# The first loads of a fused adapter, attention and MLP kernel, shared between two queues with a role read each

**Trace summary.** The page is one execution under the profiler, slowest core; times in us unless marked ns, Lnnn a source line. Parts: engine busy times, 40 slices in busy tenths (PEclk is TensorE's granted clock), DMA queues, the critical chain, the costliest instruction groups (busy, mean ns, idle before and its releaser), DMA issues.

```text
span 185.3 us, 3099 instructions
## 1 busy us (share of the span) xinstructions
PE 177.8 (96%) x1085; PEld 157.1 (85%) x1085; DVE 102.3 (55%) x255; ACT 99.3 (54%) x200; POOL 51.7 (28%) x67
## 2 busy tenths in 40 slices
PE   5899999999999999999999999999999999999972
PEld 4679999998888888888888889888999999999651
DVE  1249779855666476445212377344751035656794
ACT  3156979497947667375134265336347164375240
POOL 2221075978403898000020000301020002103541
PEclk9999999999999999999999999999999999999998
DMA  5599321257306279200000000000000000000033
GB/s 170 132 302 346 100 79 76 78 154 176 107 8 214 65 158 283 74 0 0 0 0 0 0 4 0 2 0 0 7 0 4 0 0 4 0 0 0 4 111 115
DMA packets 7823, 12.84 MB, mean 69 GB/s; under 512 B 1136, under 2 KB 2176, under 8 KB 7808
## 3 DMA queue, kind: packets, MB, share of 16 engines
q1 hardware_dynamic: 7664, 12.38, 22.2%
q10 hardware_dynamic: 144, 0.26, 0.4%
HBM read 11.59 MB, written 1.05 MB: 68 GB/s over the span
## 4 chain that ended last, share of the span: by engine, by line
PE 87%; DVE 5%; SPq 3%; issue 1%; DMA 1%; ACT 1%; DVEq 0%; ACTq 0%
PE ring L1134 52%; PE acc L1362 12%; PE acc L1385 11%; PE ring L1224 2%; PE ring L1173 2%; PE ring L1229 2%; SPq L657 2%; PE ring L1256 2%; PE ring L1239 2%; DVE res L1099 1%; DVE bn L943 1%; DMA gb<-in_expert_rows 1%; DVE res L1118 1%; PE acc L1347 1%; PE ring L1243 1%
## 5 line engine op out<-in xcount | busy, mean ns | idle before, releaser
L1134 PE MATMUL ring<-attn,w 128*128 128x512 f32 (+1 forms) x240 | 48.4, 348 | 0.0
L746 ACT ACTIVATE hidden<-ring,sv 128x512 fp32r<-128x512 f32 (+1 forms) x40 | 24.2, 606 | 44.8 <-PE ring L1134 24.6
L1026 DVE TENSOR_TENSOR hidden<-ring,hidden 128x512 fp32r<-128x512 f32 (+1 forms) x40 | 23.2, 583 | 43.5 <-ACT ring L747 43.4
L1134 PEld LDWEIGHTS ring<-attn,w 128*128 128x128 f32 x240 | 38.9, 189 | 5.5
L706 POOL TENSOR_TENSOR w<-raw,w 128x512 fp32r<-128x512 f32 x17 | 21.8, 1285 | 28.7 <-DVE w L908 24.6
L720 POOL TENSOR_TENSOR rstd<-veps,mhalf 128x2 f32<-128x2 f32 x12 | 8.3, 692 | 71.2 <-DVE veps L949 71.1
L1134 PE MATMUL ring<-cms,w 128*128 128x256 f32 (+1 forms) x144 | 24.8, 319 | 0.0
L1362 PE MATMUL acc<-hidden,w 128*128 128x512 f32 x96 | 24.4, 394 | 0.0
L1385 PE MATMUL acc<-hidden,w 128*128 128x256 f32 (+1 forms) x132 | 23.3, 322 | 0.0
L747 ACT ACTIVATE ring<-ring,sv 128x512 f32<-128x512 f32 (+1 forms) x40 | 22.9, 573 | 0.0
L1134 PEld LDWEIGHTS ring<-cms,w 128*128 128x128 f32 x144 | 21.1, 190 | 2.0 <-DVE cms L1037 0.2
(11 more groups left out here) (124 smaller groups left out, 257.6 us busy)
## 6 DMA issues: line engine op xcount, KB each, us to landing
raw<-in_weights SPq DMA_DIRECT2D x24, 256.0 KB, 2.9
raw<-in_adapters SPq DMA_DIRECT2D x8, 256.0 KB, 3.5
raw<-in_adapters SPq DMA_DIRECT2D x4, 261.5 KB, 3.7
gb<-in_expert_rows SPq DMA_DIRECT2D x4, 256.0 KB, 6.1
out_x<-res SPq DMA_DIRECT2D x8, 128.0 KB, 1.8
res<-in_xs SPq DMA_DIRECT2D x3, 256.0 KB, 4.1
res<-in_xs ACTq DMA_DIRECT2D x1, 256.0 KB, 3.4
gb<-in_expert_rows SPq DMA_DIRECT2D x4, 4.0 KB
```

The lines of the kernel that those rows point to most:

```text
L746: a.activation(hi, src, ACT.Gelu, bias=bias).then_inc(done, 1)
L1026: v.tensor_tensor(hidden[:, m % HID_SLOTS, LO, 0:w], ring[bank_of[("H1" if phase == 0 else "H2A", i, 0)]][:, 0:w], hidden[:, m % HID_SLOTS ...
L1134: ins = t.matmul(out, l, r, start=(start and n == 0), stop=(stop and n == len(todo) - 1))
```

**Old kernel.**

- time, median of 3 runs: 187.55 us (187.2 to 187.57)
- the profiled execution's time: 187.1 us
- its span: 185.3 us
- TensorE (PE) busy: 177.8 us, 96% of the span
- VectorE (DVE) busy: 102.3 us, 55%
- ScalarE (ACT) busy: 99.3 us, 54%
- GpSimd (POOL) busy: 51.7 us, 28%
- chain that ended last, by engine: PE 87%, DVE 5%, SPq 3%, issue 1%, DMA 1%, ACT 1%
- granted TensorE clock: 0.997 of full speed

**Reference program.**

```python
def adapter(role, x, W_down, b_down, W_up, b_up, gamma, beta):
    h = gelu(x @ W_down[role] + b_down[role])
    y = x + h @ W_up[role] + b_up[role]
    return layer_norm(y) * gamma[role] + beta[role]

def attention_and_mlps(x, codes, ...):
    q, k, v = x @ Wq, x @ Wk, x @ Wv
    a = softmax(q @ k.T * V ** -0.5) @ v @ Wp + bp
    cms = gelu(a @ cW1 + cb1) @ cW2 + cb2 + one_hot(codes)
    mod = gelu(concat([a, cms]) @ mW1 + mb1) @ mW2 + mb2
    return clip(x + cms + mod, 0, 1)

x = adapter(role, x, L0...)
x = attention_and_mlps(x, codes, ...)
x = adapter(role, x, L2...)
x = adapter(role, x, L3...)
```

**Change tried.** Two more pieces join x.0 on ScalarE's queue: the weight piece mn.0, and the second sequence's adapter adp.01 with its rows, for which ScalarE reads that one role itself. SyncE now begins with a read of the first sequence's role alone, then asks for mn.1, adp.00 and its rows, x.1, mn.3 and mn.2. At the next adapter, adp.02, it reads the roles of all four sequences. The loads of the vectors and codes stand behind the ninth piece of SyncE's list, which is now adp.03, and was x.2.

```diff
-EARLY = "x.0"
+EARLY = "x.0 mn.0 adp.01"
...
-            role = []
+            role = {}
+
+            def know(b):
+
+                if b in role:
+                    return
+                if not role:
+                    role[b] = sp.value_load(roles[0:1, b:b + 1], min_val=0, max_val=E - 1)
+                    return
+                _, regs = nc.values_load_multi_w_load_instructions(roles[0:1, 0:B], engines=SP_ONLY, min_val=0,
+                                                                   max_val=E - 1)
+                role.update(zip(range(B), regs))
...
                 if kind == "adp":
                     l, b = i
+                    know(b)
...
             mine = [p for p in PIECES if p not in early]
+            know(next(i[1] for kind, i in mine if kind == "adp"))
             for piece in mine:
-                if piece[0] == "adp" and not role:
-                    _, role = nc.values_load_multi_w_load_instructions(roles[0:1, 0:B], engines=SP_ONLY, min_val=0,
-                                                                       max_val=E - 1)
...
             for piece in early:
                 if piece[0] == "x":
                     src = xs[piece[1], :, :].rearrange("p (a b) -> p a b", a=KF)
+                elif piece[0] == "adp":
+                    b = piece[1][1]
+                    mine = a.value_load(roles[0:1, b:b + 1], min_val=0, max_val=E - 1)
+                    a.dma_start(raw[:, place_of[piece][1], :], adapters0[bass.ds(mine, 1), :, :]
+                                .rearrange("o p n -> p (o n)")).then_inc(landed(piece)[0], 16)
+                    a.dma_start(landed_rows(b), expert_rows[bass.ds(mine, 1), 0:ROWS4 * V]
+                                .rearrange("o (l n) -> (o l) n", l=ROWS4)).then_inc(s_rows[b], 16)
+                    continue
                 else:
                     src = weights[{"mn": 0, "w": 4}[piece[0]] + piece[1], :, :]
                 a.dma_start(source(piece), src).then_inc(landed(piece)[0], 16)
```

More of the change, by code:

```diff
@@ L614, in bias_ready @@
                     eng.wait_ge(*clipped(b, kf, "clip" if whole(i) else "lo"))
-        early = [(word.split(".")[0], int(word.split(".")[1])) for word in EARLY.split()]
+        early = [(kind, int(n) if kind != "adp" else tuple(map(int, n)))
+                 for kind, n in (word.split(".") for word in EARLY.split())]
         assert not any(place_before[piece] for piece in early)
```

**Outcome.** About level: a run takes 0.48% less time than it did.

| | before | after |
|---|---|---|
| time, median of 7 runs each | 187.55 us (187.2 to 188.02) | 186.65 us (186.37 to 187.06) |
| span of the profiled execution | 185.3 us | 184.7 us |

The ratio is 0.9952, 95% interval 0.9937 to 0.9968: the kernel became 0.90 us faster, 0.60 to 1.18 us by the interval. The profiled execution after took 186.47 us. Executions that took over 1.5% longer than the fastest of the same kernel, at a lower granted clock, are left out of the ratios.

What follows compares the result with a forecast made beforehand. The prediction took the start to be bounded by SyncE's read of the roles, which delays the first rows; removing TensorE's wait gives 187.55 - 0.7 = 186.85 us, with a little loss 186.95 us, range 186.4 to 187.7.

Steps and rivals of the forecast that it cites:

- The wait for the rows: At the start, TensorE waits 0.71 us after its warm-up for the first sequence's rows; the whole wait goes, no more.
- The size: Whole kernel: 187.55 us falls by 0.7 us to 186.85 us, with a little loss allowed: 186.95 us.
- the allowance of 0.1 us for loss on the way: Between start and end of the kernel: a little loss allowed, taking 186.85 us to 186.95 us.
- The rows early enough: SyncE's start: first rows asked for near 4.8 us, landing near 6.9 us, ahead of the warm-up's end at 7.61 us.
- What was added: SyncE's second role read, some 3.7 us, moves the third adapter's issue from 8.95 to about 10.2 us; slack remains.
- An earlier start is carried to the end: TensorE, busy for 96% of the span, should carry the 0.7 us earlier start to the kernel's end.
- the warm-up as a fixed floor at 7.61 us: At TensorE's start, the 14 warm-up matmuls finish by 7.61 us and end last after the change, limiting the gain.

**Why the prediction was right.**

**The wait for the rows was the cause.** In the kernel before, the first sequence's rows land last at TensorE's first real step (BC.0): TensorE stood idle for 0.71 us behind its warm-up. After the change the wait is gone, and BC.0 starts at 7.59 instead of 8.31 us. The kernel took 186.65 instead of 187.55 us, 0.9952 of the time before (0.9937 to 0.9968). With one weight piece alone moved to ScalarE's queue, the rows were asked for 0.62 us earlier and the kernel took 0.75 us less, most of the gain. With two of the 14 warm-up matmuls taken out of the kernel before, its time did not move (ratio 1.000, interval 0.998 to 1.002), and in its trace the wait grew to 0.90 us and BC.0 started at 8.38 us; that warm-up ended only 0.13 us sooner, so this run supports the cause by its wait and hardly by its time.

**The size.** The forecast was 186.95 us, 0.60 us saved out of 0.71 us. The two profiled spans differ by just that, 185.3 to 184.7 us, so between the traces the allowance of 0.1 us for loss on the way came out. The medians differ by 0.90 us, with 0.60 to 1.18 us as the interval: the forecast saving lies at its lower end. The profiled execution before took 187.1 us, 0.45 us less than the median there and less than any of the seven timed; the one after took 186.47 us, 0.18 us less than its median. That difference of 0.27 us is what lies between traces and medians; why the executions of the kernel before spread so is not shown.

**The rows early enough.** Forecast: asked for near 4.8 us, landing 2.06 us later, near 6.9 us. They were asked for at 3.94 us, mostly since one role is read in 1.9 us and not in the 2.7 us taken from the old, longer read; and they landed at 7.16 us, 3.22 us after the request. So the request was forecast 0.9 us too late and the trip 1.2 us too short, and that the two errors nearly cancelled, with the rows still ahead of the warm-up's end at 7.6 us, was luck. The trip of a 4 KB load is not a constant: 2.06 us in the kernel before, where the DMA engines moved 147 GB/s meanwhile, and 3.23 us at 329 GB/s in a long execution with all roles read first and 12 warm-up matmuls. The Trainium skill says of the fixed cost of a load (DMA: Bandwidth & Descriptors, Latency and other measured facts) that it depends on the load of the memory and gets smaller when that is light. These two durations agree with it in direction. The load is not all of it: with the change and 12 warm-up matmuls the trip took 2.3 us at 279 GB/s.

**What was added cost next to nothing.** Forecast: SyncE's second read moves the third adapter's request from 8.95 to about 10.2 us, and nobody feels it. The request came at 9.84 us, that adapter had landed by 12.54 us, and its product D.02 started at 16.97 us with no wait. The second adapter, forecast near 8 us, landed at 8.91 us, and its product D.01 started at 10.54 us. Its rows landed at 8.86 us, and these were only just late: BC.1, the step that needs them, started at 8.99 us, 0.13 us behind them, when the product before it had ended at 8.94 us. ScalarE's table load moved from 1.16 to 5.14 us, and the first Gelu followed at 8.97 us, earlier than before. With the second read taken out by reading all four roles first, the kernel was not faster but slower than the changed one (187.0 us, 0.9983 of before, where the change has 0.9952); that also put off the first rows, from 7.16 to 7.97 us, so it does not price the read by itself.

**An earlier start is carried to the end.** This held to within 0.1 us. The step MN.0 starts 0.62 us earlier (13.88 to 13.26 us), the long stretch from 35.9 us starts 0.60 us earlier, the span is 0.6 us shorter. The missing 0.1 us of the 0.72 went at BC.1, which the second sequence's rows held up by that much, though no wait is named: the chain shows 0.06 us of issue and a step of 0.25 instead of 0.21 us.

**One step was loose: the warm-up as a fixed floor at 7.61 us.** The prediction took the end of the warm-up for a constant. The same 14 matmuls took 5.62, 5.67, 6.07, 6.19 and 6.33 us in five traces. With the change and 12 of them the kernel took 186.38 us, 0.9947 of the time before, no clear gain, although the warm-up now ends last: they took 5.49 us. That the floor of 7.61 us held in the changed kernel's trace (the warm-up ended at 7.66 us) was luck.

**What of the change does the work.** Most of it comes from one line. With only the weight piece mn.0 moved to ScalarE's queue, and SyncE reading all roles as before, the rows were asked for 0.62 us earlier, no wait was left in the trace, and the kernel took 0.9960 of the time before (0.9948 to 0.9972), 0.75 us less. The rest of the change adds 0.15 us by the medians, and the intervals overlap, so no more is shown of it. The single read without the second adapter's own queue is harmful: 1.0047 of before, with a wait of 1.2 us for the second rows.

**What stays open.** All roles read first gave 0.32 us instead of 0.5 or more. In its profiled execution the rows landed at 7.97 us, 3.29 us after the request, and BC.0 started 0.14 us behind them; that leaves 0.2 us of gain over the kernel before and would explain most of the 0.32 us, if the rows were as late in the other executions. The same order of loads with 12 warm-up matmuls gave 0.31 us in seven of its 12 executions. The other five took 188.5 to 191.2 us, and in the one that was traced TensorE waited 1.97 us for the rows and the granted clock fell behind that wait. Whether the other long executions had the same wait, and why the trip of the rows varies, is not shown.

**What to carry to other kernels.**

When an engine's first step waits for a load, walk back along the queue that asks for it and move away whatever stands ahead of the request, cheapest first: one 0.4 us request ahead of a register read gave most of the gain here. The gain ends where the next thing ends last, and it reaches the end of the kernel only if the engine that waited is the one that stays busy. Before splitting a read in two, give every load that depends on the second half another path, or the split moves the wait from the first tile to the second.

**What the runs showed of the hardware.**

- TensorE's matmuls start slow, and the moment of the change moves from execution to execution. Two stretches of the changed kernel's warm-up (overlapping views of the same 14 matmuls):

```profile
4.29 1.49 PE L1169 MATMUL ring<-hidden 128*128 128x512 f32 x3
4.71 1.49 PE L1169 MATMUL ring<-hidden 128*128 128x512 f32 x3
...
7.04 0.62 PE L1169 MATMUL ring<-hidden 128*128 128x512 f32 x2
7.27 0.39 PE L1169 MATMUL ring<-hidden 128*128 128x512 f32 x1
```

  Starts lie 0.43 us apart at first and 0.23 us apart at the end, 512 columns each, so about the rates of 1.2 and 2.4 GHz. The granted clock of the profile reads 1.00 through both stretches, but the trace's first clock record begins only at the change: at 6.75 us here, at 6.61 us in the kernel before, and at 7.59, 7.88 and 8.18 us in the three other traces with 14 matmuls. That is also the order of the warm-up's durations, from 5.62 to 6.33 us. The Trainium skill says that the number of slow matmuls at a kernel's start varies between runs of the same kernel (TensorE: Matmul & The Clock Gate, Part 1). The traces agree: the change fell behind the start of the 11th matmul in the kernels before and after, and in the run with one read alone all 14 were slow. A warm-up matmul is therefore worth 0.23 or 0.43 us, and taking two out saved only 0.13 to 0.18 us of warm-up in the traces with 12 slow ones, against 14 of which the last ran fast.
- A wait of 1.97 us for the rows was followed by a granted clock of 0.50 until about 12.2 us, in which a product took 1.99 us instead of 1.06; waits of 0.71, 0.90 and 1.22 us were not followed by it in their traces. A shorter warm-up with a wait behind it may therefore cost: of 12 executions each, 3 (the kernel before with 12 matmuls) and 5 (all roles read first, with 12 matmuls) took over 188 us, and none of 23 of the kernel before on that chip did. With 14 matmuls and all roles read first it was 1 of 12. That the clock fell behind a wait is traced in one of them; of the others only the lower mean clock of 0.98 to 0.99 is known.
- Reading one role into a register at the start took 1.9 us (0.84 + 0.83 + 0.18 us), reading four 3.4 us later in the same kernel (1.72 + 0.48 us and the rest value by value). Most of it is the two accesses at its start, so reading one value instead of four saved less than half.
